# Two reorderings of VectorE's queue in a four-layer attention kernel: cross-attention normalisation and local-attention shares

## The chip, the cores and the metric

One core of one Trainium2 chip runs the whole program. The metric is device time in microseconds; a run's time is that of one launch, and the median of the runs counts. Engines are named as the profile names them: PE is TensorE (PEld its weight loads), DVE is VectorE, ACT is ScalarE, POOL is GpSimd, SP is SyncE. All operands are fp32.

## The reference, cut to what matters

Sixteen batches of 256 tokens by 256 features pass through four layers, each a cross attention on a context of 77 tokens and a feed-forward part. Six stages follow each other: L0, L1x (the second cross attention), L1f (the local attention, two layers a and b), L2x, L2f, L3. The change touches L1x and L1f.

```python
# L1x: one head of 256
x = x + softmax(Q(layernorm(x)) @ K(ctx).T / 16) @ V(ctx)
# L1f, both layers, on h = layernorm(x):
qkv = shift_token(h) @ wqkv              # 8 heads of 64
q, k = rotary(l2norm(q) * qs, l2norm(k) * ksc)
sim = where(mask, -big, 8 * q @ k.T)     # blocks of 128 tokens, one block back
o = softmax(sim) @ v
z = h + o @ wo
n = (s - mean(s)) / sqrt(var(s) + eps) * g + b,  s = shift_token(z)
a, g = split(n @ w1 + b1);  h = z + (a * gelu(g)) @ w2 + b2
# after layer b:  x = x + h
```

## The kernel before, in words

All sixteen batches stay on the chip in the tile `X` (seen as `XR[:, i, x]`: round i, stream x). Each engine has its own program, written out by hand, and runs it strictly in order; semaphores (class `Link`) say when a result is ready and when a PSUM bank is free again. Each stage runs eight rounds, and in each round two batches: stream 0 (here the following stream) with PSUM banks 0 to 3 and stream 1 (the leading stream) with banks 4 to 7. The leading stream runs ahead by the length of a "head".

The order within an engine is set by `by_turns` (L238): every piece of work is a Python generator, a `yield` ends a turn, and each turn takes the following stream's piece first, then the leading stream's. Where a `yield` stands therefore decides what stands in front of what in the queue of that engine. No planner decides anything; the DMA queues are not touched by the change.

**Normalisation** (class `Front`). `ln_stats` (L349 to L354, DVE) takes mean and variance of a batch, `ln_power` (L368, POOL) raises the variance to the power -1/2, `ln_apply` (L361, DVE) writes the tile `h`. PE then transposes `h` (L377 in L1x, L2353 in L1f).

**L1x** (`single`, stream functions from L890). PE order of a round, where 1 is the leading stream: scores of 1 (L956); transposes of h of 0 (L377), keys of 0 (L934); transposes of the probabilities of 1 (L963); queries (L942) and values (L947) of 0; output of 1 (L970); scores of 0 (L956), transposes of the context of 1 (L927); L963 of 0; L377 and L934 of 1 for the next round; L970 of 0; L942 and L947 of 1. DVE takes the row maxima (`dve_tail`, L1028, L1030), for which ACT waits with the exponentials (L994), the reciprocal of the sums (L1033), the addition to X (L1038), the bias of the values (L1022) and the normalisation (`dve_head`).

**L1f** (`local`, stream functions from L2296). A head of 14 turns and a tail of 7 per layer. Head: `dve_head` begins layer a with the normalisation; ACT copies the transposed h (L2497, L2498), PE projects q, k, v (L2361), ACT copies and squares (L2503, L2505, L2508), POOL forms the rotary part (L2570) and a power (L2574), DVE applies the rotary tables (L2601 to L2617); PE transposes q and k (L2373) and computes scores for query block 0 (L2384) and block 1 (L2393). In turn 9 DVE masks block 0 and takes its maxima (L2637, L2643), in turn 10 block 1; ACT's exponentials (L2521) follow in the same turns. In turns 11 and 12 DVE forms the shares, that is, it divides the exponentials by their sums (L2647, L2649), block 0 and then block 1; PE transposes them (L2409, the `turn` function, in turns 11 and 12) and multiplies by v (L2419). Tail: output projection (L2448), shift (L2457, L2459), second normalisation (L2661 to L2676, POOL L2583), its transposes (L2466), then in tail turns 4 to 6 six chunks of the gated product: PE L2475, ACT's gelu (L2552, with a table load), DVE's product (L2685), last L2486 and the additions (L2690 to L2698).

The leading stream's head turns 9 to 12 fall beside the following stream's tail turns 2 to 5. This place is called the crossing below; it occurs for the leading stream's layer b in each of eight rounds and for its next layer a in seven.

## Time and profile before

| | us |
|---|---|
| runs | 4917.89, 4903.54, 4918.16; median 4917.89 |
| the profiled execution's own time | 4926.24 |
| its span | 4924.4 |
| L1x within the span | 1078 to 1259 |
| L1f within the span | 1259 to 3089 |
| L0, before them; L2x, L2f and L3, behind them | 0 to 1078; 3089 to 4924 |

PE is busy for 84% of the span, PEld 61%, DVE 53%, ACT 38%, POOL 19%. Busy shares are averages over six stages with different limits, so what the change is worth is to be read from the two stages alone: which wait ends last before PE's next instruction, and at which clock PE then runs. In a timeline row the bracket tells how long the engine stood idle and whose work released it; the granted clock is a fraction of PE's full speed of 2.4 GHz.

### The profile page before, as it was taken

The page shows a single profiled execution, that of the slowest core. Times are in us where ns is not written, and L with a number is a line of the kernel's source. Part 1 is how long each engine was busy: PE and PEld are TensorE (multiplying, and loading weights), DVE is VectorE, ACT ScalarE, POOL GpSimd, SP SyncE. Part 2 cuts the span into 40 slices and gives each one's busy share as a digit, 9 for nine tenths or more (in the row PEclk, how much of TensorE's full clock was granted, in tenths as well). Part 3 has the DMA queues.
Part 4 walks back from the last instruction along what each step waited for, and adds up shares of the span by engine and source line. Part 5 has one row for each costly group of instructions (what it writes and reads, how often), then busy time and mean ns, then how long its engine had stood idle before and what let it go on. Part 6 is the DMA issues. An engine that isn't in the chain of part 4 may idle for free.

```text
span 4924.4 us, 65649 instructions
## 1 busy us (share of the span) xinstructions
PE 4149.3 (84%) x24740; PEld 2991.3 (61%) x24740; DVE 2611.7 (53%) x6085; ACT 1867.7 (38%) x3931; POOL 952.9 (19%) x806
## 2 busy tenths in 40 slices
PE   5999999977788888888888888788688788599997
PEld 3777777756555555555665556455455565486665
DVE  2899999863445544444545454577533355421113
ACT  1566666542344444444444443122233233112221
POOL 0333333320222222222222221000000000140004
PEclk7999999988899988999999998777799999599998
DMA  3000000020000000000000000100000102111113
GB/s 109 2 2 2 2 2 2 1 78 8 1 1 1 1 1 1 1 1 1 1 1 1 1 1 1 64 5 4 1 1 1 56 5 80 42 70 47 46 46 114
DMA packets 73909, 98.74 MB, mean 20 GB/s; under 512 B 8044, under 2 KB 62336, under 8 KB 73472
## 3 DMA queue, kind: packets, MB, share of 16 engines
q1 hardware_dynamic: 63648, 74.08, 4.6%
q0 software_dynamic: 6144, 16.79, 1.1%
q8 instruction: 204, 3.34, 0.3%
q10 hardware_dynamic: 3808, 3.67, 0.2%
q14 instruction: 105, 0.86, 0.1%
HBM read 63.31 MB, written 31.20 MB: 19 GB/s over the span
## 4 chain that ended last, share of the span: by engine, by line
PE 53%; DVE 26%; issue 11%; ACT 6%; POOL 3%; DMA 1%; SPq 1%; DVEq 0%; POOLq 0%; ACTq 0%; another core or an unknown queue 0%
PE psum L2475 8%; PE psum L2361 8%; PE psum L1490 5%; PE psum L2486 4%; DVE arena L2113 3%; DVE arena L764 3%; PE psum L1505 2%; DVE arena L2122 2%; ACT arena L2521 2%; PE psum L2448 2%; PE psum L596 2%; PE psum L518 2%; PE psum L1462 1%; DVE arena L756 1%; PE psum L2409 1%
## 5 line engine op out<-in xcount | busy, mean ns | idle before, releaser
L2475 PE MATMUL psum<-arena 128*128 128x256 f32 (+1 forms) x1536 | 414.2, 432 | 34.6 <-ACT arena L2543 34.6
L2361 PE MATMUL psum<-arena,hT 128*128 128x512 f32 x768 | 386.0, 657 | 42.8 <-ACT hT L2498 42.8
L2475 PEld LDWEIGHTS psum<-arena 128*128 128x128 f32 (+1 forms) x1536 | 315.6, 210 | 132.5 <-ACT arena L2543 45.8
L368 POOL TENSOR_TENSOR rstd<-variance,minus_half 128x2 f32<-128x2 f32 x128 | 91.0, 711 | 1351.4 <-DVE variance L354 1351.4
L2054 POOL TENSOR_TENSOR arena<-arena 128x1024 f32<-128x1024 f32 x128 | 281.1, 2211 | 362.1 <-ACT arena L1973 184.7
L2361 PEld LDWEIGHTS psum<-arena,hT 128*128 128x128 f32 x768 | 157.4, 212 | 230.6 <-issue 181.4
L2685 DVE SCALAR_TENSOR_TENSOR arena<-psum,cols,arena 128x256 f32<-128x256 f32 x192 | 92.1, 481 | 351.7 <-PE psum L2475 202.6
L2521 ACT ACTIVATE arena<-arena,small 128x256 f32<-128x256 f32 (+1 forms) x512 | 225.0, 442 | 137.2 <-DVE small L2643 137.2
L1490 PE MATMUL psum<-arena 128*128 x568 | 266.9, 592 | 0.0
L1898 PE MATMUL psum<-hT,arena 128*128 128x256 f32 x1024 | 242.1, 389 | 16.5 <-DVE arena L2080 16.5
L2570 POOL TENSOR_TENSOR arena<-arena 128x256 f32<-128x256 f32 x256 | 182.8, 739 | 284.4 <-ACT arena L2503 284.4
L2574 POOL TENSOR_TENSOR small<-small,minus_half 128x16 f32<-128x16 f32 x64 | 209.5, 3273 | 118.4 <-DVE small L2604 116.7
L1898 PEld LDWEIGHTS psum<-hT,arena 128*128 128x128 f32 x1024 | 192.8, 193 | 52.2 <-DVE arena L2080 22.9
L764 DVE RECIPROCAL arena<-psum 128x512 f32<-128x512 f32 x48 | 161.1, 3356 | 117.4 <-PE psum L542 117.4
L2122 DVE SCALAR_TENSOR_TENSOR arena<-arena,small 128x1024 f32<-128x1024 f32 x96 | 202.1, 2105 | 3.4
L2113 DVE SCALAR_TENSOR_TENSOR arena<-arena,small 128x1024 f32<-128x1024 f32 x128 | 191.5, 1496 | 11.1 <-ACT arena L1983 11.1
L2486 PE MATMUL psum<-arena 128*128 128x256 f32 (+1 forms) x768 | 191.4, 394 | 0.7 <-DVE arena L2685 0.7
L1778 DVE TENSOR_TENSOR arena<-psum,arena 128x512 f32<-128x512 f32 x71 | 49.1, 691 | 263.1 <-PE psum L1490 263.1
L2601 DVE TENSOR_REDUCE small<-arena 128x16 f32<-128x1024 f32 x64 | 77.9, 1217 | 204.5 <-ACT arena L2508 204.5
L518 PE MATMUL psum<-arena 32*77 32x256 f32 x1536 | 131.3, 409 | 47.0 <-DVE arena L756 22.5
L537 PE MATMUL psum<-arena 77*32 77x256 f32 x1536 | 134.1, 418 | 39.6 <-ACT arena L652 16.7
L2486 PEld LDWEIGHTS psum<-arena 128*128 128x128 f32 (+1 forms) x768 | 135.2, 189 | 48.7 <-issue 35.5
(307 smaller groups left out, 8945.8 us busy)
## 6 DMA issues: line engine op xcount, KB each, us to landing
arena<-L_sorted SPq DMA_DIRECT2D x71, 128.0 KB, 2.1
L_sorted_out<-arena SPq DMA_DIRECT2D x71, 128.0 KB, 1.7
L_sorted<-arena SPq DMA_DIRECT2D x17, 512.0 KB, 6.9
arena<-in_ctx SPq DMA_DIRECT2D x64, 77.0 KB
arena<-in_L3f_g SPq DMA_DIRECT2D x9, 512.0 KB, 7.3
arena<-in_L3f_u SPq DMA_DIRECT2D x9, 512.0 KB, 8.0
arena<-in_L3f_d SPq DMA_DIRECT2D x9, 512.0 KB, 8.6
out<-X SPq DMA_DIRECT2D x16, 256.0 KB, 2.6
```

The costliest lines, as they stand in the source:

```text
L518: pe.matmul(psum[0:S2, c0 + r, e * TOK:(e + 1) * TOK], Kd[g, c, e, :], QT[g, c, :], start=True, stop=False)
L764: dve.reciprocal(rden.rearrange("p a b -> p (a b)"), bank(c0 + 1)).then_inc(Bb.free, 1)
L1490: ins = pe.matmul(bank(b), slotsT[t % 2][:, k, :], arena[:, bass.ds(at + (q * KD + k) * FF3, FF3)], start=k == 0, stop=k == KD - 1)
L1898: ins = pe.matmul(psum[:, b, q * TOK:(q + 1) * TOK], wt[n][:, k, m * P:(m + 1) * P], hT[:, k, :], start=k == 0, stop=k == KD - 1)
L2054: pool.tensor_tensor(S[hh], x, y, ALU.add).then_inc(S_l.ready, 1)
L2113: dve.scalar_tensor_tensor(E[hh % 2], S[hh].rearrange("p a b -> p (a b)"), thr[:, j, hh:hh + 1], E[hh % 2], ALU.is_ge, ALU.mult).then_inc( ...
L2122: dve.scalar_tensor_tensor(G[j], E[hh % 2], rz[:, j, hh:hh + 1], G[j], ALU.mult, ALU.add, accum_out=left[:, j, 0:1] if last else None).the ...
L2361: ins = pe.matmul(bank(c0 + c), hT[:, k, j * P:(j + 1) * P], wt["wqkv"][:, k, c * INNER:(c + 1) * INNER], start=k == 0, stop=k == KD - 1)
L2475: ins = pe.matmul(psum[0:M, c0 + c, 0:TOK], wt["w1"][:, k, at + m * P:at + m * P + M], hsT[:, k, :], start=k == 0, stop=k == KD - 1)
L2486: ins = pe.matmul(psum[:, c0, j * D:(j + 1) * D], hid[0:M, m, j * P:(j + 1) * P], wt["w2"][0:M, m, :], start=m == 0, stop=m == NHC - 1)
L2521: ins = act.activation(Pj[j][:, hh, :], Pj[j][:, hh, :], ACT.Exp, scale=QK_SCALE, bias=nmax[:, j, hh:hh + 1], accum_out=den[:, j, hh:hh + 1])
L2574: pool.tensor_tensor(rn[:, j, :], ssq[:, j, :], minus_half[:, 0:2 * WH], ALU.pow).then_inc(rn_l.ready, 1)
```

## The change

**L1x.** The turn-wise DVE and POOL programs are replaced by lists written out. DVE normalises both streams' first batches ahead of everything. Then per round: maxima, sums and *then the normalisation of the next batch* of stream 1, the values of 0, the addition of 1, and the same for 0. One step counter is used for the whole stage instead of one per round. POOL does the powers in the same order. PE, ACT and SP keep their programs.

**L1f.** The `yield` behind the maxima of block 1 is gone and one is added at the head's end, so that the shares of block 0 are formed in the turn of block 1's maxima, and those of block 1 one turn ahead too. The normalisation of layer a is done in the head only for the first round; for the others it is done in tail turn 3 of layer b, with a bank wait loosened by `later=3` (the tile h is free by then), and its power on POOL in the same turn.

```diff
@@ L1x @@
-            def pool_head(pool, i):
+            def pool_norm(pool, i):
                 f.ln_power(pool, s, i)
...
-            def dve_head(dve, i):
+            def dve_norm(dve, i):
                 f.ln_stats(dve, s, i, steps[0], XR[:, i, x])
                 f.ln_apply(dve, s, i, XR[:, i, x])
...
         def dve(dve):
             steps[0] = step = Steps()
             begin(dve, s)
-            halves_first(pair, "dve", dve)
+            dve.wait_ge(loaded["base"], LOADS["base"])
+            one, zero = pair[1], pair[0]
+            last = nb // 2 - 1
+            one["norm"](dve, 0)
+            zero["norm"](dve, 0)
+            one["values"](dve, 0)
+            for i in range(nb // 2):
+                one["maxima"](dve, i)
+                one["sums"](dve, i)
+                if i < last:
+                    one["norm"](dve, i + 1)
+                zero["values"](dve, i)
+                one["add"](dve, i)
+                zero["maxima"](dve, i)
+                zero["sums"](dve, i)
+                if i < last:
+                    zero["norm"](dve, i + 1)
+                zero["add"](dve, i)
+                if i < last:
+                    one["values"](dve, i + 1)
@@ L1f, pool_head and pool_tail @@
-                if l == "a":
+                if l == "a" and i == 0:
                     f.ln_power(pool, s, i)
...
                 pool.tensor_tensor(rs, var, minus_half[:, 0:NT], ALU.pow).then_inc(rs_l.ready, 1)
-                for _ in range(6):
+                yield
+                if l == "b" and i + 1 < nb // 2:
+                    f.ln_power(pool, s, i + 1)
+                for _ in range(5):
                     yield
@@ L1f, dve_head @@
-                if l == "a":
+                if l == "a" and i == 0:
...
                     dve.tensor_scalar(nmax[:, j, :], mx[:, j, :], -QK_SCALE, None, ALU.mult).then_inc(nmax_l.ready, 1)
-                    yield
+                    if j == 0:
+                        yield
                 for j in range(NT):
...
                     yield
+                yield
                 yield
                 yield
@@ L1f, dve_tail, tail turn 3 @@
                 yield
+                if l == "b" and i + 1 < nb // 2:
+                    f.ln_stats(dve, s, i + 1, step, XR[:, i + 1, x])
+                    f.ln_apply(dve, s, i + 1, XR[:, i + 1, x], "Ta", later=3)
                 yield
```

In the rows below the changed file's lines of L1x are up to 10 lower and those of L1f 9 to 14 higher than before.

DVE in L1x, where one half round passes into the next: before. L1022 is the values' bias, L1028 and L1030 the maxima, L1033 the sums' reciprocal, L1038 the addition; the number in `h1` or `h0` is the stream.

```order
L349 BN_STATS stats0<-X 128x6 x2
L352 BN_AGGR moments0<-stats0 128x2 x2
L354 TENSOR_SCALAR variance0<-moments0 128x2
L361 TENSOR_SCALAR h0<-X,moments0,rstd0 128x256 x2
L1028 TENSOR_REDUCE small<-psum 128x2
L1030 TENSOR_SCALAR small<-small 128x2
L1033 RECIPROCAL small<-small 128x2
L1022 TENSOR_TENSOR arena<-psum,rows 77x256
L1038 SCALAR_TENSOR_TENSOR X<-psum,small,X 128x256 x2
L1042 MEMSET pad 128x1
```

The same place of the changed kernel (L1013 bias, L1018 and L1020 maxima, L1024 reciprocal, L1030 addition):

```order
L1018 TENSOR_REDUCE small<-psum 128x2
L1020 TENSOR_SCALAR small<-small 128x2
L1024 RECIPROCAL small<-small 128x2
L349 BN_STATS stats0<-X 128x6 x2
L352 BN_AGGR moments0<-stats0 128x2 x2
L354 TENSOR_SCALAR variance0<-moments0 128x2
L361 TENSOR_SCALAR h0<-X,moments0,rstd0 128x256 x2
L1030 SCALAR_TENSOR_TENSOR X<-psum,small,X 128x256 x2
L1034 MEMSET pad 128x1
L1013 TENSOR_TENSOR arena<-psum,rows 77x256
```

The normalisation of a stream's next batch has moved behind that stream's own maxima and reciprocal; it stood in front of the other stream's maxima.

DVE in L1f at a crossing, from the end of block 1's maxima (L2643): before. L2685 is the other stream's gated product.

```order
L2643 TENSOR_SCALAR small<-small 128x8
L2685 SCALAR_TENSOR_TENSOR arena<-psum,cols,arena 128x256 x2
L2647 RECIPROCAL small<-small 128x8
L2649 TENSOR_TENSOR arena<-arena,small 128x1024
L2685 SCALAR_TENSOR_TENSOR arena<-psum,cols,arena 128x256 x2
L2647 RECIPROCAL small<-small 128x8
L2649 TENSOR_TENSOR arena<-arena,small 128x2048
L2685 SCALAR_TENSOR_TENSOR arena<-psum,cols,arena 128x256
```

The changed kernel (L2652 end of the maxima, L2657 and L2659 the shares, L2699 the gated product):

```order
L2652 TENSOR_SCALAR small<-small 128x8
L2657 RECIPROCAL small<-small 128x8
L2659 TENSOR_TENSOR arena<-arena,small 128x1024
L2699 SCALAR_TENSOR_TENSOR arena<-psum,cols,arena 128x256 x2
L2657 RECIPROCAL small<-small 128x8
L2659 TENSOR_TENSOR arena<-arena,small 128x2048
L2699 SCALAR_TENSOR_TENSOR arena<-psum,cols,arena 128x256 x3
```

Block 0's shares now stand ahead of the first two products of the other stream, and block 1's ahead of the next two.

DVE in L1f at the crossing beside a tail b, between the leading stream's maxima of block 0 (ending in L2643) and of block 1: before.

```order
L2637 ISA small 128x1
L2643 TENSOR_SCALAR small<-small 128x8
L2635 MEMSET pad 128x1
L2637 ISA arena,small<-psum,consts 128x256
L2637 ISA small 128x1
```

The changed kernel (L2652 ends block 0's maxima):

```order
L2652 TENSOR_SCALAR small<-small 128x8
L349 BN_STATS stats0<-X 128x6 x2
L352 BN_AGGR moments0<-stats0 128x2 x2
L354 TENSOR_SCALAR variance0<-moments0 128x2
L361 TENSOR_SCALAR h0<-X,moments0,rstd0 128x256 x2
L2644 MEMSET pad 128x1
```

The following stream's normalisation for the next round now stands between the leading stream's two blocks of maxima.

## Rows read from the trace of the kernel before

**Rows 1.** The page, busy time (share) and instructions of each engine.

```profile
PE 4149.3 (84%) x24740; PEld 2991.3 (61%) x24740; DVE 2611.7 (53%) x6085; ACT 1867.7 (38%) x3931; POOL 952.9 (19%) x806
```

**Rows 2.** Windows of both stages: length; busy us (instructions) per engine; PE clock; DMA.

```profile
1078.00:1259.30 181.30, 132.26 (x640) 110.93 (x640) 57.59 (x218) 51.55 (x177) 10.43 (x15) 0.80 0.16 56
...
1259.30:3089.00 1829.70, 1531.52 (x7872) 1070.70 (x7872) 897.50 (x2516) 784.19 (x2019) 424.13 (x368) 0.90 0.00 1
```

**Rows 3.** Waits of PE in the second cross attention: us, times, longest.

```profile
PE psum L377 <- DVE h L361: 26.5, 14, 2.3
...
PE psum L927 <- DMA arena<-in_ctx: 7.4, 1, 7.4
```

**Rows 4.** Timeline of its round, PE and DVE: start, us, engine, line [idle <-releaser].

```profile
1180.13 1.12 PE L956 MATMUL psum<-arena 128*128 128x77 f32 x8
...
1180.44 0.74 DVE L349 BATCH_NORM_STATS2 stats<-X 128x6 f32<-128x256 f32 x2
...
1182.48 0.73 DVE L361 TENSOR_SCALAR h<-X,moments,rstd 128x256 f32<-128x256 f32 x2 [0.81 <-POOL rstd L368]
...
1183.36 0.63 PE L377 MATMUL psum<-consts,h 128*128 128x128 f32 x4 [2.11 <-DVE h L361]
...
1184.67 0.39 PE L963 MATMUL psum<-consts,arena 128*77 128x128 f32 x2
...
1191.01 0.45 PE L963 MATMUL psum<-consts,arena 128*77 128x128 f32 x2 [1.36 <-ACT arena L994]
...
1193.03 1.08 PE L377 MATMUL psum<-consts,h 128*128 128x128 f32 x4 [1.58 <-DVE h L361]
```

**Rows 5.** Windows, as Rows 2: six rounds of that stage; its slow part.

```profile
1115.07:1244.98 129.91, 99.45 (x482) 83.42 (x480) 44.29 (x169) 38.49 (x132) 8.34 (x12) 0.82 0.03 8
...
1192.90:1199.40 6.50, 6.37 (x21) 5.65 (x22) 0.99 (x4) 1.14 (x3) 0.00 (x0) 0.50 0.01 3
```

**Rows 6.** Waits of PE in one round of the local stage.

```profile
PE psum L2409 <- DVE arena L2649: 7.9, 4, 2.0
```

**Rows 7.** Timeline where probabilities meet the other stream's gate products, as Rows 4.

```profile
2066.39 1.00 ACT L2543 ACTIVATE arena<-psum,cols 128x256 f32<-128x256 f32 x2
...
2066.82 0.17 DVE L2643 TENSOR_SCALAR small<-small 128x8 f32<-128x8 f32 x1
...
2067.44 6.63 PE L2475 MATMUL psum<-arena 128*128 128x256 f32 x16 [2.23 <-ACT arena L2543]
...
2072.63 0.84 ACT L2552 ACTIVATE arena<-psum,cols 128x256 f32<-128x256 f32 x2
...
2074.73 1.23 DVE L2649 TENSOR_TENSOR arena<-arena,small 128x1024 f32<-128x1024 f32 x1
...
2076.02 1.29 PE L2409 MATMUL psum<-consts,arena 128*128 128x128 f32 x8 [1.95 <-DVE arena L2649]
...
2077.10 5.15 PE L2475 MATMUL psum<-arena 128*128 128x256 f32 x16
...
2085.26 2.00 PE L2409 MATMUL psum<-consts,arena 128*128 128x128 f32 x16 [1.99 <-DVE arena L2649]
```

**Rows 8.** Window, as Rows 2, inside the stretch of Rows 7.

```profile
2076.90:2080.10 3.20, 3.20 (x10) 2.58 (x10) 0.00 (x0) 1.48 (x3) 0.00 (x0) 0.50 0.00 0
```

**Rows 9.** Timeline of PE around the normalisation, three places in one round.

```profile
1991.07 0.63 PE L2353 MATMUL psum<-consts,h 128*128 128x128 f32 x4 [1.38 <-DVE h L361]
...
1992.68 5.32 PE L2361 MATMUL psum<-arena,hT 128*128 128x512 f32 x12
...
2022.71 1.16 PE L2384 MATMUL psum<-arena 64*128 64x128 f32 x16 [0.83 <-ACT arena L2516]
...
2029.75 2.07 PE L2361 MATMUL psum<-arena,hT 128*128 128x512 f32 x2 [2.80 <-ACT hT L2498]
...
2134.12 1.16 PE L2384 MATMUL psum<-arena 64*128 64x128 f32 x16 [0.83 <-ACT arena L2516]
...
2142.92 8.15 PE L2361 MATMUL psum<-arena,hT 128*128 128x512 f32 x12 [2.80 <-ACT hT L2498]
```

More of the change, by code:

```diff
@@ L1001, in act_tail, with dve_values, dve_maxima @@
                 yield
-            def pool_head(pool, i):
+            def pool_norm(pool, i):
                 f.ln_power(pool, s, i)
-                yield
-                yield
-                yield
-            def pool_tail(pool, i):
-                yield
-                yield
-                yield
-            def dve_head(dve, i):
+            def dve_norm(dve, i):
                 f.ln_stats(dve, s, i, steps[0], XR[:, i, x])
                 f.ln_apply(dve, s, i, XR[:, i, x])
-                yield
-                yield
+            def dve_values(dve, i):
                 ready(dve, 1, i, "V")
                 dve.tensor_tensor(V, psum[0:S2, c0 + 1, 0:D], rows[0:S2, slice(*ROW_AT[s + "_bv"])], ALU.add).then_inc(b[1].free, 1)
-                yield
-            def dve_tail(dve, i):
+            def dve_maxima(dve, i):
                 step = steps[0]
@@ L1030, in dve_tail, with dve_sums, dve_add @@
                 dve.tensor_scalar(nmax, mx, -D ** -0.5, None, ALU.mult).then_inc(nl.ready, 1)
-                yield
+            def dve_sums(dve, i):
                 dve.wait_ge(El.ready, El.n(s, i) + 1)
                 dve.reciprocal(rden, den).then_inc(b[2].free, 1)
-                yield
+            def dve_add(dve, i):
                 taken(dve, 2, i, "S")
@@ L1042, in dve_tail @@
                 dve.memset(pad[:, x:x + 1], 0.0).then_inc(updated, 1)
-                yield
             return dict(sync_first=sync_first, sync_next=sync_next, pe_head=pe_head, pe_tail=pe_tail,
-                        act_head=act_head, act_tail=act_tail, pool_head=pool_head, pool_tail=pool_tail,
-                        dve_head=dve_head, dve_tail=dve_tail)
+                        act_head=act_head, act_tail=act_tail, pool_norm=pool_norm, norm=dve_norm, values=dve_values,
+                        maxima=dve_maxima, sums=dve_sums, add=dve_add)
         pair = [stream(x) for x in range(2)]
@@ L1076, in pool @@
             begin(pool, s)
-            halves_first(pair, "pool", pool)
-            for i, more in rounds(pool):
-                halves(pair, "pool", pool, i, more)
+            pool.wait_ge(loaded["base"], LOADS["base"])
+            for i in range(nb // 2):
+                pair[1]["pool_norm"](pool, i)
+                pair[0]["pool_norm"](pool, i)
         def dve(dve):
@@ L1083, in dve @@
             begin(dve, s)
-            halves_first(pair, "dve", dve)
+            dve.wait_ge(loaded["base"], LOADS["base"])
[4 more added lines that the diff above has]
+            one["values"](dve, 0)
+            for i in range(nb // 2):
+                one["maxima"](dve, i)
[11 more added lines that the diff above has]
+                    one["values"](dve, i + 1)
             dve.wait_ge(dve_steps, step.done)
             dve.sem_clear(dve_steps)
-            for i, more in rounds(dve):
-                steps[0] = step = Steps()
-                halves(pair, "dve", dve, i, more)
-                dve.wait_ge(dve_steps, step.done)
-                dve.sem_clear(dve_steps)
         return dict(sync=sp, tensor=pe, scalar=act, gpsimd=pool, vector=dve)
@@ L2643, in dve_head @@
                     dve.tensor_scalar(nmax[:, j, :], mx[:, j, :], -QK_SCALE, None, ALU.mult).then_inc(nmax_l.ready, 1)
-                    yield
+                    if j == 0:
+                        yield
                 for j in range(NT):
```

## The prediction

> **What bounds the kernel now.** The page comes first: PE is busy for 84% of the span and no other engine for more than 53% [rows 1]. Time is won only where PE stops standing idle or runs at its higher clock. The windows of the two touched stages follow: L1x takes 181.3 us at a mean clock of 0.80, with PE busy for 132.3 us; L1f takes 1829.7 us at 0.90, with 1531.5 us busy [rows 2]. Both stages have idle time and half-clock time. Then I asked for whom PE waits.
>
> In L1x it waits 26.5 us, in 14 waits, for DVE's normalised h, and once 7.4 us for a context that a DMA brings early in the stage [rows 3]. The timeline of one round shows why. PE's scores start at 1180.13 and end 1.12 us later; DVE then normalises stream 0 (1180.44 to 1183.21, a round trip to POOL included), and PE's transposes of it start only at 1183.36, after 2.11 us idle. In the other half PE waits 1.36 us for the exponentials and 1.58 us for h of stream 1 [rows 4]. Behind these two waits lie 6.5 us at clock 0.50, the 1.2 GHz level, with PE busy for 6.37 us of them; six rounds took 129.9 us, so a round is 21.65 us [rows 5].
>
> In L1f one round has four waits of PE on the shares (L2649), 7.9 us in all [rows 6]. Two of them stand in each crossing: PE finishes the gate products of the other stream at 2074.07 and waits 1.95 us for block 0's shares, and later 1.99 us for block 1's. DVE began block 0's shares at 2074.7, behind its two products, though it had finished the maxima at 2067.0 and ACT had finished block 0's exponentials before 2066.39, when it turned to L2543. The two products had waited for ACT's gelu, which started only at 2072.63 [rows 7]. Shortly after the first wait PE runs 3.2 us at clock 0.50 again [rows 8].
>
> **The change part by part.** Durations are those of the one profiled execution, 4926.24 us by itself (span 4924.4). It lies 8.3 us above the median of 4917.89.
>
> *L1x, waits.* With h made ahead, the transposes follow the scores at once. PE then needs the exponentials of stream 1: from the end of DVE's normalisation (1183.21) to L963 (1184.67) it took 1.5 us [rows 4], and L377 and L934 fill about 1.3 us of the time from the scores' end to there, so some 0.4 us of the 2.11 stay. The 1.36 us for the exponentials stay (the maxima come behind the same addition as before); the 1.58 go. That is 1.7 + 1.6 = 3.3 us a round.
>
> *L1x, clock.* The change does not say what the clock does, so I bound it: nothing is gained, or all of the 6.37 us of half-clock work shrinks by half, 3.2 us a round. I take the upper end, as the fall came behind two waits close together (1.36 and 1.58), and one of them goes, while the single wait of 2.11 us in the first half had no fall behind it: L963 at 1184.67 still runs at the full rate, 0.39 us against 0.45 later [rows 4]. A round becomes 21.65 - 6.5 = 15.1 us. Six rounds give 39 us, the partial rounds at both ends 4 us, together **43 us**. What was won before the DMA's context arrives is lost in that wait, so I count nothing there. The reset of the step counter that disappears each round is too short for any row; I take 0, as PE does not wait for it.
>
> By the Trainium skill, page "TensorE: Matmul & The Clock Gate", section "Part 4: PE-mode transpose", transposes do not count as busy PE in the way matmuls do. In the new order the 1.36 us wait is flanked by transposes (L927, L963, L377), so by that rule the fall would come in every round all the same, and L1x would give about 24 us rather than 43. The 2.11 us idle of the trace is followed by transposes too and had no fall, which speaks against the rule mattering at this length.
>
> *L1f, shares.* Block 0's shares now start at 2067.0 and are ready some 6 us before PE wants them; their cover is ACT's block 1 exponentials and PE's gate products. Block 1's start behind the two products, about 2074.6, and take about 2.5 us, twice block 0's 1.23 as the tile is twice as large; PE wants them after L2409 (to 2075.15), sixteen gate products (half of 6.63 us at the full rate) and L2419, not before 2079. Both waits go: 1.95 + 1.99 = 3.94 us in each of 15 crossings, 59.1 us [rows 7]. The total for the four waits of a round, 7.9, says that both crossings look alike [rows 6]. Where the following stream is in its head the shares of block 1 move ahead of rotary work that waits for ACT anyway; PE does not wait there, so I take 0.
>
> *L1f, clock.* The slow 3.2 us begin within a microsecond behind the first of these waits [rows 7, 8]. Bounds: nothing, or half of 3.2. Without the wait PE works from 2067.44 on with no gap, so I take 1.6 us a crossing, 24 us.
>
> *L1f, the normalisation between two maxima.* At the seven crossings beside a tail b, DVE does 2.8 us of normalisation before block 1's maxima [rows 4]. Queued behind it on DVE are those maxima, on ACT block 1's exponentials and behind them the gelu, for which PE's third gate product needs its bank. The gelu moves from 2072.63 to about 2075.4 and DVE's product to 2076.4 at the latest, while PE would be ready at 2075.15 [rows 7]. This costs between 0 (if DVE's own slack covers it) and 1.3 us; I take 0.8, the order of events being certain, and 7 x 0.8 = 5.6 us. In the leading stream's tail b the same work, and its power put ahead of the rotary work on POOL, falls in a stretch where DVE waits for ACT's squares, so I take 0.
>
> *L1f, the normalisation that leaves the head.* At a round's start PE waited 1.38 us for h. In the other place the stretch from L2384 to L2361 took 8.80 us (2134.12 to 2142.92) with the normalisation in DVE's queue and 7.04 us (2022.71 to 2029.75) in the layer without it, 1.76 more [rows 9]. Both go, 3.1 us in seven rounds, 22 us. Late next is ACT's copy of h behind its exponentials (2.80 us), which stays.
>
> Sum of L1f: 59.1 + 24 - 5.6 + 22 = **99.5 us**. With L1x, 142.5 us: 4926.2 - 142.5 = 4783.7, and 8.3 less as a median, **4775 us**.
>
> **The rivals.**
> - *The clock falls as often as before.* The waits go, the slow stretches stay: 19.5 us less from L1x and 24 us less from L1f, 4819 us. For it: stretches at 0.50 follow other waits too, such as the 6.5 us in L1x [rows 5]. Chance 0.20; the skill's rule on transposes, named above, would be part of it.
> - *The normalisation eats its crossings.* If gelu and product come so late that the seven crossings gain nothing of their 5.5 us, 33 us more are lost than I took, 4808 us. Against it: PE has 6.6 us of gate work as cover [rows 7]. Chance 0.08.
> - *More of the clock comes back.* The projections behind the 2.80 us wait took 8.15 us where the same twelve took 5.32 elsewhere [rows 9]. If they ran fast in both layers of eight rounds, 16 x 2.8 = 45 us go too, 4730 us. Against it: the 2.80 us wait stays. Chance 0.06.
> - *Every gain is taken up by another wait* (ACT's gelu and copies, or the change not moving what PE waits for): 4918 us. Against it: the order of DVE really changes and PE's next needs are ready in the rows. Chance 0.04.
> - *Slower: DVE stands at the shares.* DVE is strictly in order, and at the crossing both share steps now stand ahead of the products that free PE's banks. If it had to wait there for a whole block of exponentials each time (up to 5.2 us, from L2543's end at 2067.4 to the gelu at 2072.63), a crossing would lose 10.4 us in place of 3.9. That is 15 x 6.5 = 97 us more, with no clock gain: 4926 - 43 - 22 + 97 = 4958, 4950 as a median. It turns the sign once a crossing grows by more than 65 / 15 = 4.3 us. Against it: block 0's exponentials were done before DVE's maxima, and block 1's before the gelu that DVE had to wait for anyway [rows 7]. Chance 0.02.
>
> **How the numbers follow.** My forecast has a chance of 0.60 and by the bounds of its terms a range of its own of 4750 to 4800. The range of 8 in 10 takes in the two rivals with less gain and the side of the larger one: 4735 to 4830. A measurement of this kernel can tell 0.3%, some 15 us, from no change. Faster by more is every case but two: 0.94; no change 0.04; slower 0.02.
>
> **What would show it.** In the changed profile: L1x about 138 us long at a clock near 0.95, with no wait of L377 on L361 behind the first round and L963's wait on L994 kept; the round of L1f about 212 us against 225.3; no wait of the shares' transposes (L2409 before) on DVE at the crossings; the 2.80 us wait for the copy of h still there; exponentials of block 1 at the tail-b crossings starting 2 to 3 us later against their hs transposes. I am wrong if PE's waits at the crossings only change their releaser from DVE's shares to ACT's gelu, or if the clock of L1x stays near 0.80.

## The result, and the profile after

| | before | after |
|---|---|---|
| median, us (lowest to highest, 4 runs each) | 4918.02 (4903.54 to 4924.41) | 4766.12 (4757.78 to 4769.67) |
| the profiled execution's own time; its span | 4926.24; 4924.4 | 4769.67; 4767.8 |
| L1x ends at | 1259.2 | 1219.7 |
| L1f ends at (its length) | 3087.1 (1827.9) | 2921.3 (1701.7) |
| the rest, L2x to L3 | 1837.3 | 1846.5 |

The ratio is 0.9693 with an interval of 0.9668 to 0.9718, 152 us less; forecast was 4775 with a range of 4735 to 4830. The spans differ by 156.6 us: 39.5 in L1x (forecast 43), 126.2 in L1f (forecast 99.5), and 9.2 lost again in stages that the change does not touch (forecast 0). A stage's end is the last addition to X in it.

The page, as [rows 1]:

```profile
PE 4086.3 (86%) x24740; PEld 2956.6 (62%) x24740; DVE 2609.4 (55%) x6085; ACT 1863.7 (39%) x3931; POOL 978.8 (21%) x806
```

The instruction counts are the same; PE is 63 us less busy for the same work, at a mean granted clock of 0.915 against 0.905. The windows of L1x and L1f, as [rows 2], then one round of L1f (from an addition of stream 0 to the next):

```profile
1074.80:1219.80 145.00, 115.65 (x640) 98.51 (x640) 60.22 (x224) 50.74 (x177) 11.16 (x16) 0.87 0.21 73
1219.80:2922.00 1702.20, 1472.59 (x7872) 1040.98 (x7872) 893.11 (x2508) 781.05 (x2019) 449.58 (x368) 0.93 0.00 1
...
1897.12:2105.34 208.22, 182.71 (x986) 129.12 (x985) 111.29 (x313) 97.28 (x252) 56.36 (x46) 0.94 0.00 1
```

The same round of the kernel before, in the execution read for the prediction:

```profile
1987.53:2212.81 225.28, 190.65 (x986) 133.11 (x985) 111.69 (x312) 97.71 (x252) 53.04 (x46) 0.91 0.00 1
```

A round is 17.06 us shorter. PE's busy time gives 7.9 of that, its idle time 9.1. The prediction's own terms say 3.2 and 10.2 for such a round (idle: 7.9 for shares and 3.1 for h less 0.8 for the gelu). So the waits went nearly as forecast, and the surplus is clock. How much of it belongs to the change, a second execution of the kernel before answers below.

**L1x.** PE's waits in the stage, as [rows 3]:

```profile
PE psum L963 <- ACT arena L994: 9.7, 7, 1.5
PE psum L927 <- DMA arena<-in_ctx: 9.4, 1, 9.4
PE psum L927 <- DMA arena<-in_L1x_wv: 9.1, 1, 9.1
PE psum L970 <- ACT arena L999: 0.5, 1, 0.5
```

The 26.5 us for h are gone, L963's wait on L994 is what it was (9.7 us, 7 times), and the two DMA waits are 3.1 us longer together (7.4 to 9.4 and 8.0 to 9.1). Two windows of one round each, from the values' bias of one to the next:

```profile
1146.78:1161.12 14.34, 12.85 (x82) 11.01 (x80) 7.47 (x28) 6.31 (x22) 1.40 (x2) 1.00 0.05 13
1189.81:1207.48 17.67, 16.18 (x82) 13.79 (x80) 7.55 (x28) 6.31 (x22) 1.40 (x2) 0.81 0.04 10
```

Seven rounds have the 1.37 us wait. Behind five of these waits PE stays at full clock, as in the first window; behind two, the first and the sixth, it falls, as in the second window. PE's timeline around the 1.37 us wait, in the first and in the second:

```profile
1154.19 0.30 PE L927 MATMUL psum<-consts,arena 77*128 77x77 f32 x2
1155.85 0.44 PE L963 MATMUL psum<-consts,arena 128*77 128x128 f32 x2 [1.37 <-ACT arena L994]
1156.13 0.60 PE L377 MATMUL psum<-consts,h 128*128 128x128 f32 x4
...
1197.22 0.30 PE L927 MATMUL psum<-consts,arena 77*128 77x77 f32 x2
1198.89 0.71 PE L963 MATMUL psum<-consts,arena 128*77 128x128 f32 x2 [1.37 <-ACT arena L994]
1199.39 1.06 PE L377 MATMUL psum<-consts,h 128*128 128x128 f32 x4
```

Same order, same wait, same transposes on either side (L927, L963, L377): L377 takes 0.60 us once and 1.06 the other time. The wait alone does not decide whether the clock falls. In the kernel before, the 2.11 us wait for h shows the same: behind it the queries L942 ran at full rate in the round of [rows 4] (second line), but not in another round of the same execution.

```profile
1161.96 3.68 PE L942 MATMUL psum<-hT,arena 128*128 128x256 f32 x8
...
1184.94 1.99 PE L942 MATMUL psum<-hT,arena 128*128 128x256 f32 x8
```

**L1f.** PE's waits in that round, all of 0.7 us and more, as [rows 6]:

```profile
PE psum L2367 <- ACT hT L2504: 5.6, 2, 2.8
PE psum L2481 <- ACT arena L2549: 5.5, 2, 3.2
PE psum L2399 <- DVE small L2646: 3.2, 4, 1.1
PE psum L2472 <- DVE arena L2687: 2.8, 2, 1.4
PE psum L2379 <- DVE arena L2626: 2.2, 2, 1.1
PE psum L2425 <- ACT arena L2535: 2.0, 2, 1.0
PE psum L2463 <- DVE arena L2672: 1.8, 4, 0.7
PE psum L2390 <- ACT arena L2522: 1.7, 2, 0.8
PE psum L2481 <- ACT arena L2558: 0.7, 1, 0.7
```

No wait for shares and none for h is left; the copy of h (2.8 us, twice) stays. A crossing beside a tail a, as [rows 7] (L2652 maxima, L2659 shares, L2558 gelu, L2415 transposes of shares, L2481 gate products):

```profile
1973.95 1.23 DVE L2659 TENSOR_TENSOR arena<-arena,small 128x1024 f32<-128x1024 f32 x1
...
1979.63 0.84 ACT L2558 ACTIVATE arena<-psum,cols 128x256 f32<-128x256 f32 x2
...
1981.01 1.04 PE L2415 MATMUL psum<-consts,arena 128*128 128x128 f32 x8
...
1981.84 2.29 DVE L2659 TENSOR_TENSOR arena<-arena,small 128x2048 f32<-128x2048 f32 x1
1981.88 3.62 PE L2481 MATMUL psum<-arena 128*128 128x256 f32 x16
...
1986.45 2.00 PE L2415 MATMUL psum<-consts,arena 128*128 128x128 f32 x16
```

Block 0's shares are ready 5.8 us before PE wants them, block 1's 2.3 us before. Neither transpose has a bracket, and the sixteen gate products take 3.62 us in place of 5.15. A crossing beside a tail b, where the normalisation stands between the two maxima:

```profile
2076.13 0.73 DVE L361 TENSOR_SCALAR h<-X,moments,rstd 128x256 f32<-128x256 f32 x2 [0.81 <-POOL rstd L368]
...
2080.00 0.51 ACT L2527 ACTIVATE arena<-arena,small 128x256 f32<-128x256 f32 x1 [1.69 <-DVE small L2652]
...
2085.88 3.72 PE L2481 MATMUL psum<-arena 128*128 128x256 f32 x16 [0.67 <-ACT arena L2558]
```

ACT stands 1.69 us for block 1's maxima, the gelu comes later by about that, and PE waits 0.67 us for it: the price that the prediction put at 0.8. Against their hs transposes the exponentials of block 1 start 1.8 us later than before (7.74 us behind them, 5.95 before); 2 to 3 us were forecast.

### The profile page after: what moved, and what is told of

It is laid out like the page before. It is cut to its first block, busy times and chain, and to the rows that moved or that the text cites. A ratio compares the mean times of both kernels' runs of the same rounds, so it can differ in the third digit from the quotient of the medians.

```text
span 4767.8 us, 65642 instructions
## 1 busy us (share of the span) xinstructions
PE 4086.3 (86%) x24740; PEld 2956.6 (62%) x24740; DVE 2609.4 (55%) x6085; ACT 1863.7 (39%) x3931; POOL 978.8 (21%) x806
## 4 chain that ended last, share of the span: by engine, by line
PE 54%; DVE 24%; issue 12%; ACT 6%; POOL 3%; SPq 1%; DMA 1%; DVEq 0%; POOLq 0%; ACTq 0%; another core or an unknown queue 0%
PE psum L2367 8%; PE psum L2481 7%; PE psum L1496 5%; PE psum L2492 4%; DVE arena L2119 3%; DVE arena L764 3%; PE psum L1511 3%; DVE arena L2128 2%; PE psum L2454 2%; ACT arena L2527 2%; PE psum L596 2%; PE psum L1468 2%; PE psum L518 2%; PE psum L537 2%; PE psum L542 1%
## 5 line engine op out<-in xcount | busy, mean ns | idle before, releaser
L2481 PE MATMUL psum<-arena 128*128 128x256 f32 (+1 forms) x1536 | 391.3, 415 | 47.1 <-ACT arena L2549 42.4
L2367 PE MATMUL psum<-arena,hT 128*128 128x512 f32 x768 | 367.3, 631 | 42.8 <-ACT hT L2504 42.8
L2481 PEld LDWEIGHTS psum<-arena 128*128 128x128 f32 (+1 forms) x1536 | 297.6, 198 | 137.3 <-ACT arena L2549 51.4
L2576 POOL TENSOR_TENSOR arena<-arena 128x256 f32<-128x256 f32 x256 | 208.2, 841 | 338.2 <-ACT arena L2509 338.2
L2699 DVE SCALAR_TENSOR_TENSOR arena<-psum,cols,arena 128x256 f32<-128x256 f32 x192 | 91.4, 480 | 256.9 <-PE psum L2481 128.5
L2492 PE MATMUL psum<-arena 128*128 128x256 f32 (+1 forms) x768 | 191.4, 394 | 0.7 <-DVE arena L2699 0.7
L2589 POOL TENSOR_TENSOR small<-small,minus_half 128x2 f32<-128x2 f32 x32 | 22.3, 697 | 748.6 <-DVE small L2684 748.6
L1606 ACT ACTIVATE arena<-psum 128x512 f32<-128x512 f32 x71 | 42.5, 599 | 315.0 <-PE psum L1496 315.0
```

Source lines behind the costliest of these rows:

```text
L2367: ins = pe.matmul(bank(c0 + c), hT[:, k, j * P:(j + 1) * P], wt["wqkv"][:, k, c * INNER:(c + 1) * INNER], start=k == 0, stop=k == KD - 1)
L2481: ins = pe.matmul(psum[0:M, c0 + c, 0:TOK], wt["w1"][:, k, at + m * P:at + m * P + M], hsT[:, k, :], start=k == 0, stop=k == KD - 1)
L2492: ins = pe.matmul(psum[:, c0, j * D:(j + 1) * D], hid[0:M, m, j * P:(j + 1) * P], wt["w2"][0:M, m, :], start=m == 0, stop=m == NHC - 1)
```

## The experiments

Lines are those of each kernel, so the shares' transposes are L2409 or L2415, and so on.

### The parts alone

`e1_l1x_only` is the kernel before with the new L1x; `e2_shares_only` has only the shares' turns moved, `e3_norm_only` only the normalisation ahead, `e4_l1f_both` both edits of L1f and the old L1x.

```diff
@@ e2: dve_head @@
-                    yield
+                    if j == 0:
+                        yield
...
+                yield
@@ e3: dve_head, dve_tail (pool alike) @@
-                if l == "a":
+                if l == "a" and i == 0:
...
+                if l == "b" and i + 1 < nb // 2:
+                    f.ln_stats(dve, s, i + 1, step, XR[:, i + 1, x])
+                    f.ln_apply(dve, s, i + 1, XR[:, i + 1, x], "Ta", later=3)
```

> Only the second cross attention's new VectorE and GpSimd lists; the local attention as before. If its gain is its own, 40 us of the 152 belong to it (it became 39.5 us shorter in the changed kernel's trace): 4878 us, rounds of 14.3 us with now and then one of 17.6. If the half-clock stretches depend on what follows or on chance, only the two waits go: 4894 us.

> Only the shares a turn ahead in the local attention. If the two waits of each crossing and the half-clock stretch behind them are the main part: 15 x 5.6 = 84 us less, 4834 us, a round of 225.3 - 11.2 = 214 us. If only the waits count: 59 us less, 4859 us. The projections behind the wait for the copy of h should keep 8.2 us if their faster run comes from the normalisation, and go to about 7 us if the clock's phase does it.

> Only the next batch's normalisation in layer b's tail; the shares stay behind the other stream's products. If the parts are coupled, the 2.7 us put between the maxima push exponentials, gelu, products and with them both shares back by 2.3 us at seven crossings, and of the 22 us won about 6 are left: 4912 us, with waits of PE on the shares of about 4 us there. If they are independent: 22 us less, 4896 us.

> Both changes in the local attention, the cross attention as before. The local stage should take 1702 us as in the changed kernel, 126 us less: with 9 us lost in untouched stages 4801 us, with nothing lost there 4792 us. If the losses in untouched stages come from when each stage starts, the lengths of L2x to L3 differ by some us from kernel to kernel among these four with no order in it.

| kernel | median, us | ratio to before (interval) | L1x ends at | L1f, us |
|---|---|---|---|---|
| before, run beside these four | 4905.45 (15 runs) | 1 | | |
| e1 | 4876.20 | 0.992 (0.9885 to 0.9955) | 1219.7 | 1800.6 |
| e2 | 4806.38 | 0.9782 (0.9747 to 0.9817) | 1259.5 | 1706.1 |
| e3 | 4908.81 | 0.999 (0.9969 to 1.0011) | 1264.5 | 1806.4 |
| e4 | 4803.12 | 0.9776 (0.9741 to 0.981) | 1253.2 | 1703.7 |

The new L1x ends where it did in the whole change; over all the kernels run, its end lies between 1214.0 and 1220.4 us, that of the old one between 1253.2 and 1264.5. e1's clock also falls behind two of its waits, this time in the first two rounds (17.6 us each), and the other rounds take 14.34 us. The shares alone give nearly all of L1f's gain, and more than either expectation (4806 us; 4834 and 4859 were named). The normalisation alone gives nothing, and on top of the shares 2.4 us (1706.1 to 1703.7), in one profile each, which the medians (4806.38 and 4803.12, intervals overlapping) do not tell from nothing. The waits of e3's round tell why it gives nothing alone:

```profile
PE psum L2409 <- DVE arena L2652: 9.8, 4, 3.9
```

Before it was 7.9, longest 2.0 [rows 6]: the wait for h is gone, and DVE, which now normalises between the maxima, is that much later at the shares. PE's idle time of e3's round is 35.8 us, and 36.1 in the unchanged kernel of g1 below. Behind e2's shares the same edit takes 2.2 us of idle time out of a mean round (27.7 to 25.5): with the shares ahead the normalisation does free idle time. PE's busy time rises by 1.2 us at once (181.5 to 182.7).

A surprise was e1. Its L1f has the code of before, but is 27.3 us shorter (1800.6 against 1827.9).

### The unchanged kernel again, and the shares one at a time

`g1_before_again` is the kernel before without any change. `g2_share0_only` puts only block 0's shares into the turn of block 1's maxima, `g3_share1_only` leaves these and brings only block 1's shares a turn forward.

```diff
@@ g2: dve_head @@
                 nmax_l.ready, 1)
-                    yield
+                    if j == 0:
+                        yield
...
                 share_l.ready, 1)
                     yield
+                    if j == 0:
+                        yield
@@ g3: dve_head @@
                 share_l.ready, 1)
-                    yield
+                    if j == 1:
+                        yield
+                yield
```

> The kernel before, unchanged, for a second profile of the same program. If its rounds in the local stage can settle at two lengths, as the one with only the cross attention changed suggests, this profile shows 225.3 us again with 41 us at half clock, or 221.9 us with about 31 us. If the first trace was the only pattern, every round is 225.3 us and the kernel-to-kernel differences come from the edits.

> The kernel before with only block 0's shares a turn ahead. By the waits: 1.95 us of each crossing go and the half-clock stretch behind this wait, 1.6 us: 15 x 3.55 = 53 us, 4855 us against about 4908. The 1.99 us wait for block 1's shares stays. If moving block 0 only lets PE meet block 1's shares earlier, the wait for them grows and the gain is smaller: 4880 us.

> The kernel before with only block 1's shares a turn ahead; block 0's stay behind the two products. The 1.95 us wait and its half-clock stretch stay, the 1.99 us go: 15 x 2 = 30 us, 4878 us. If the clock settles on round lengths rather than on single waits, the gain differs from 30 us by one or more steps of 27 us over the stage.

One round of L1f of g1, g2 and g3 (one window row from each, as the round shown of before):

```profile
1975.63:2197.50 221.87, 185.74 (x986) 131.17 (x985) 111.36 (x312) 97.68 (x252) 53.05 (x46) 0.93 0.00 1
```

```profile
1960.84:2176.06 215.22, 183.56 (x986) 129.28 (x985) 111.71 (x313) 97.40 (x252) 53.03 (x46) 0.94 0.00 1
```

```profile
1967.26:2185.72 218.46, 188.13 (x986) 132.31 (x985) 111.53 (x313) 97.56 (x252) 56.35 (x46) 0.92 0.00 1
```

The unchanged kernel has rounds of two lengths. In the execution read for the prediction all rounds took 225.28 us at a clock of 0.91; in g1 they take 221.87 at 0.93 (221.65 to 221.84 at first), with PE 4.9 us less busy and 1.5 us more idle. Over the stage that is 27.2 us (1827.9 against 1800.7). The times of the kernel before fit this only loosely: of the fifteen runs beside e1 to e4 nine lie between 4893.5 and 4910.0 us and six between 4922.1 and 4929.6, with none between, but seven of its other runs lie between 4911.1 and 4918.2. So two lengths are shown by two profiles, and the times do not show that there are only two. Nothing in the program chooses; which execution one happens to profile decides what the gain of a change seems to be.

The clock part of the surplus is of this kind too. Of the twelve projections behind the wait for the copy of h, which took 8.15 us in [rows 9] and take 7.12 in the changed kernel, g1 has this row, without any change (first line), and e2, with the shares moved and the normalisation where it was, the other:

```profile
2017.84 7.11 PE L2361 MATMUL psum<-arena,hT 128*128 128x512 f32 x12 [2.80 <-ACT hT L2498]
...
2190.28 5.42 PE L2361 MATMUL psum<-arena,hT 128*128 128x512 f32 x12 [2.80 <-ACT hT L2498]
```

In other rounds of e2 they take 7.11 to 7.73 us. The normalisation is not needed for their faster run, then, nor is the change.

Against the shorter form, block 0's shares ahead give L1f 41.0 us (1759.7), block 1's 21.8 us (1778.9), both 94.6 us (1706.1), 32 us more than the two added. The medians agree in order: 0.9895 (0.9858 to 0.9931), 0.9931 (0.9903 to 0.9959), and 0.9782 for both. They are 4866 and 4884 us, where the waits and their stretch gave 4855 and 4878. Each alone takes away just its own two waits of the four; the ones left are

```profile
PE psum L2409 <- DVE arena L2650: 4.0, 2, 2.0
```

in g2 (PE's four took 8.2 us in g1), and in g3

```profile
PE psum L2409 <- DVE arena L2649: 3.9, 2, 1.9
```

g2's round above is 6.65 us shorter than g1's, 4.2 of it waits for shares, and it is the shortest of three that repeat (215.2 to 217.8 us, mean 216.2, 5.7 less than g1's). g3's, the same in all rounds, is 3.4 us shorter, though 4.3 us of waits for shares are gone, and PE is 2.4 us *more* busy: part of what that wait was worth came back as half-clock time. With both edits the mean round falls by 12.7 us (e2's rounds do not settle; they take 208.1 to 211.4 us). Why both together give more than the two added was not tried further; in g2's and g3's mean rounds PE is 0.8 us less and 2.4 us more busy than in g1's, in e2's 4.2 us less, so that the surplus stands in the clock.

### Taking the next waits away

Three edits of the changed kernel, each aimed at a wait of its round. `e5_norm_later` moves stream 0's normalisation behind the second pair of products, so that it no longer stands between the maxima. `e6_hT_first` lets ACT copy the leading stream's transposed h ahead of the following stream's exponentials of block 0 (the 2.8 us wait). `e7_hs_first` brings stream 0's copy of the transposed hs (L2549) a turn forward, ahead of the same kind of exponentials (3.2 us). `e8_all_three` is all of them, `g4_hT_and_norm_later` e5 and e6 together.

```diff
@@ e5: dve_tail; stream 0's power on POOL three turns later @@
+                def ahead():
+                    if l == "b" and i + 1 < nb // 2:
+                        f.ln_stats(dve, s, i + 1, step, XR[:, i + 1, x])
+                        f.ln_apply(dve, s, i + 1, XR[:, i + 1, x], "Ta", later=3 if x else 1)
+                if x:
+                    ahead()
...
+                    if m == 3 and not x:
+                        ahead()
@@ e6: act_head, exponentials; copy taken out of the leading head @@
                 for j in range(NT):
+                    if j == 0 and not x:
+                        if l == "a":
+                            pair[1]["act_copy_h"](act, i, "b")
+                        elif i + 1 < nb // 2:
+                            pair[1]["act_copy_h"](act, i + 1, "a")
@@ e7: act_tail @@
                 yield
-                yield
+                if x:
+                    yield
...
                 ins.then_inc(b[1].free, 1)
+                if not x:
+                    yield
                 yield
```

> The changed kernel, but stream 0's normalisation in layer b's tail stands behind the fourth gated product and its power likewise, no longer between the leading stream's two blocks of maxima. If that place costs what it showed (PE waits 0.67 us for the gelu and up to 0.9 us more for the copy in front of the gate products), 7 x 0.7 to 1.6 us go: 4755 to 4761 us. If the clock takes up what small waits give, the round stays at 208.2 us: 4766 us.

> The changed kernel, but ACT copies the leading stream's transposed h ahead of the following stream's exponentials of block 0. In 15 places PE waits 2.80 us for that copy and then runs the projections at half clock for 3.5 us. If that wait bounds the stretch: 15 x 2.8 = 42 us less, with the clock staying up 26 us more: 4700 to 4725 us. If the copies of q, k and v behind the exponentials are next, PE only waits there: 4766 us or little less.

> The changed kernel, but ACT copies the following stream's second normalised tile ahead of the leading stream's exponentials of block 0. PE's 2.4 and 3.2 us waits in front of the gate products go. If the gelu behind the exponentials is the bound of the crossing, PE gets them back as a wait for the bank that the gelu frees: 15 x 0.5 to 1.2 us, 4748 to 4758 us. If PE's own work was the bound, all goes: 15 x 2.8 = 42 us, 4724 us.

> The three last edits together. If they act apart: the sum of their gains, 4690 to 4720 us. If a gain in one place of a round is given back by the clock in the other: about what the best of them gives alone.

> The copy of h first on ACT and stream 0's normalisation later, without the edit of the gate products' tile, which alone cost 23 us. If that edit hurts in company too: below all others, 4715 to 4730 us. If it hurts only while PE still waits for the copy of h: no better than these two together with it, 4738 us or more.

| kernel | median, us | ratio to before (interval) | L1f, us | mean round, us; PE busy; idle |
|---|---|---|---|---|
| after | 4766.12 | 0.9693 (0.9668 to 0.9718) | 1701.7 | 208.22; 182.71; 25.51 |
| e5 | 4758.23 | 0.9697 (0.9661 to 0.9733) | 1701.6 | 208.23; 183.55; 24.68 |
| e6 | 4750.50 | 0.9686 (0.9648 to 0.9724) | 1691.6 | 207.14; 180.98; 26.15 |
| e7 | 4789.21 | 0.9747 (0.9711 to 0.9783) | 1722.2 | 211.25; 184.08; 27.16 |
| e8 | 4737.79 | 0.9645 (0.9609 to 0.968) | 1681.2 | 205.22; 180.83; 24.38 |
| g4 | 4749.54 | 0.9668 (0.9633 to 0.9703) | 1689.6 | 207.12; 181.84; 25.29 |

The last column is the mean of the seven rounds between the eight additions of stream 1. Those of after and e5 are alike; those of e6 (206.1 to 207.7 us), g4 (206.2 to 207.5) and e8 (202.3 to 207.7) are not.

**e5** did what it was to do and gained nothing that its interval can tell from the changed kernel. The wait of L2481 for the gelu is gone from its round; PE is 0.8 us more busy, and the round is as long as before to 0.01 us. The 0.7 us went into half-clock time. The median lies in the range that was expected if the wait were worth its length (4755 to 4761), but L1f took 1701.6 us against 1701.7, so it is the other expectation that came true; the 8 us of the median are not L1f's.

**e6** lets PE start its projections without the 2.8 us wait, at full clock; the next wait stands a few instructions later:

```profile
1924.86 5.42 PE L2367 MATMUL psum<-arena,hT 128*128 128x512 f32 x12
1930.11 1.04 PE L2415 MATMUL psum<-consts,arena 128*128 128x128 f32 x8
1932.97 5.42 PE L2367 MATMUL psum<-arena,hT 128*128 128x512 f32 x12 [1.82 <-ACT arena L2514]
...
1946.55 1.09 PE L2379 MATMUL psum<-consts,arena 128*128 128x128 f32 x8 [2.22 <-DVE arena L2636]
```

ACT's copies of q, k and v now stand behind its exponentials (1.82 us), and the transposes of q and k wait 2.22 us for the rotary part, 1.1 before. So the 5.6 us of waits a round were not saved but moved: PE's idle time rose by 0.6 us a round (25.51 to 26.15), and what made the round shorter is 1.7 us less busy time, that is, clock. The stage is 10 us shorter (1691.6 against 1701.7) in one profile, that of the fastest of its four runs; the medians' intervals overlap, so the times do not show a gain. The 4700 to 4725 us that were expected if the wait bounded the stretch did not come.

**e7** made it slower, by 23 us in the medians. The intervals of the two ratios, each against its own runs of before, just overlap (0.9711 and 0.9718), but none of its four runs (4778.03 to 4792.23) reaches those of the changed kernel (4757.78 to 4769.67), and L1f is 20.5 us longer. Both expectations were of a gain. PE's timeline at the crossing beside a tail a:

```profile
1978.03 3.72 PE L2481 MATMUL psum<-arena 128*128 128x256 f32 x16
1981.87 1.09 PE L2415 MATMUL psum<-consts,arena 128*128 128x128 f32 x8
1986.12 5.41 PE L2481 MATMUL psum<-arena 128*128 128x256 f32 x16 [3.16 <-ACT arena L2561]
```

The first sixteen gate products start at once, where they waited 2.37 us in the changed kernel. But the third and fourth need banks that the gelu must empty, and the gelu stands behind the same exponentials as before: the wait is now 3.16 us in a later place, and the products behind it run at half clock (5.41 us where they took 3.62). A wait in front of ACT's exponentials was merely moved behind them.

**e8** has the lowest median of all versions, 4737.79 us, with all its runs (4730.52 to 4752.77) below all of the changed kernel's, though the intervals of the ratios overlap. Its L1f is 20.5 us shorter than the changed kernel's. Beside e5 and e6 (g4) the edit of e7 seems to gain, where alone it loses 23 us: 12 us in the medians, with intervals that overlap, and 8.4 us in L1f in one profile each. Why it should help in that company is only partly seen: over seven rounds PE's waits for the hs copy and the gelu (L2481) come to 33.5 us in e8 and 39.9 in g4. In one round, at the crossing beside a tail a, PE stands 1.90 us for the gelu, 3.16 in e7:

```profile
1967.79 4.96 PE L2481 MATMUL psum<-arena 128*128 128x256 f32 x16
1972.58 1.04 PE L2415 MATMUL psum<-consts,arena 128*128 128x128 f32 x8
1975.53 3.72 PE L2481 MATMUL psum<-arena 128*128 128x256 f32 x16 [1.90 <-ACT arena L2571]
```

Which of the two other edits lets the gelu come sooner was not tried by itself. The three edits do not simply add (4690 to 4720 us were named for that), nor is all given back (about 4750): 4737.79 lies between. g4 came out at 4749.54, as expected (4738 or more) if e7's edit hurts only while PE still waits for the copy of h.

## Why the prediction was right, and which steps were off

**L1x, waits: right.** Full-clock rounds are 14.35 us against the 15.1 forecast. Part of that is the 0.4 us expected to stay of the first wait: it is not there, PE has no wait at that L963.

**L1x, clock: the upper end was right on average.** It is not "no fall"; two of seven rounds still fall and take 17.6 us. The mean of the seven is 15.3 us, and the stage gave 39.5 us of the 43: six rounds 37.3 of 39, the two ends 2.2 of 4. The granted clock over the last 105 us is 0.93; over the whole stage it is 0.87, where 0.95 was named, and from 1078 on the stage took 141.8 us, where 138 were. One reason given for the upper end was a misreading: that the 2.11 us wait had no fall behind it holds for the round of [rows 4], not for the one at 1161.96 shown above. The change takes this wait away, so the misreading did not hurt the sum. By the Trainium skill, "TensorE: Matmul & The Clock Gate", "Part 4: PE-mode transpose", transposes do not count as busy PE as matmuls do. Taken as a rule for this wait, it let the fall come every round and the stage give 24 us; five rounds at full clock with that wait between transposes speak against it here. The prediction's own argument against it, the 2.11 us wait without a fall, carries less, since that wait had one in another round. That transposes have no weight at all in the two rounds that fall, these traces cannot show.

**L1f, shares and their clock: the places right, one size too small.** Both waits went at all crossings, with nothing in their place. From hs's transposes (L2472) to L2492 a crossing beside a tail a took 31.19 us and takes 25.38, 5.81 less; the prediction had 3.94 of waits and 1.6 of clock, 5.54. Beside a tail b it is 5.49 less, against 4.74. L1f as a whole gained 126.2 us against the execution that I read, and 99.0 against the shorter form of the same kernel, where 99.5 were forecast: 27 us of the surplus are the form of the execution, which none of the rows at hand could show. Against a round of g1 PE's idle time fell by 10.6 us (forecast 10.2) and its busy time by 3.0 (forecast 3.2). The two edits divide this otherwise than forecast, though. The shares alone gave 94.6 us against 83.1, and the step that was too small is the clock term of 24 us, which counted only the 3.2 us stretch behind the first wait [rows 8]: in e2's mean round PE is 8.5 us less idle than in g1's (forecast 7.9) and 4.2 us less busy (forecast 3.2), some 34 us over eight rounds.

**The normalisation between the maxima: right.** 0.67 us against 0.8. In e5, where it stands elsewhere, this wait is gone.

**The normalisation that leaves the head: wrong.** 22 us were forecast; with the 5.6 us lost at the crossings, a net of 16.4. The difference of e2 and e4 is 2.4 us in L1f, and 3 in the medians. The step took idle time in front of PE as time of the stage. Both places were freed: L2384 to L2361 takes 7.04 us in both layers. Over seven rounds e4's PE is 15.1 us less idle than e2's, close to the 16.4. The waits for h (17.6 us), for block maxima (4.1) and for the rotary part (2.2) went, those for the gelu (4.7) and for the shifted z (3.3) came. But PE is 8.3 us more busy, the same instructions at a lower clock (0.94 against 0.95), so that the seven rounds give 6.7 us; the other 4.3 were lost at the ends of the stage, most of it before the first addition, for which these traces show no cause.

**What cancelled.** The normalisation gave 14 us less than forecast, the stages behind cost 9.2 us, L1x 3.5; on the other side stand 27 us for the length of the rounds read, 11.5 us more from the shares, and 2 us by which L1f differs between e4 and the whole change. The total came out 9 us from its forecast for a median, closer than its parts, and that closeness is luck. The stages behind L1f run the same instructions in both kernels; among the profiles here their length ranges from 1832.2 to 1849.7 us, and the unchanged kernel had 1837.3 and, in g1, 1844.9, so 9 us there is no effect of the change that can be told from this spread.

**The rivals.** That the clock falls as often as before (4819) is out: 4766. That the normalisation eats its crossings (4808) is out: they gained 5.49 us. That more of the clock comes back (4730) is not borne out by the projections it named: 7.12 us behind a wait that stays, and 7.11 in g1 without the change. That DVE stands at the shares did not happen at the crossings, where the exponentials were ready at both share steps. In the following stream's head it does happen, 3.00 us twice a round in front of L2657, and PE does not wait there.

## What to carry to other kernels

Where an engine runs strictly in order, look for work that was ready long before its place in the queue, and ask of each such step whether something else stands behind it: the shares moved because nothing did; the normalisation, put between two maxima, had the exponentials and the gelu behind it, and gave nothing that the times can show, alone or with the shares out of its way. Price a removed wait as what the round loses, not as what the wait row says, since small ones are handed to the next wait or to half-clock time. And profile the unchanged kernel twice before reading a gain of half a per cent from a stage of many equal rounds.

## What the runs showed of the hardware that I had not expected

- **Equal rounds settle on a few lengths.** Every round of L1f in the execution first read took 225.28 us, in g1 221.87, with the same instructions, and in e3 221.87 again although its waits are others; g3 settled at 218.45, e7 at 211.6, and after, e4 and e5 at 208.2 (208.22, 208.19, 208.21) although e5 has 0.7 us less of waits. g2, e6, g4 and e8 go through three lengths in turn, and e2 does not settle. Between the two forms of the unchanged kernel, and between after and e5, what differs is the share of the round at half clock (0.91 against 0.93, 0.94 against 0.93). A gain smaller than the distance of two such lengths may vanish (e5). That one that crosses it may count for more than its waits (both shares together: 94.6 us, alone 41.0 and 21.8) fits these numbers, but what makes a round settle was not tested.
- **The same wait may or may not bring the half clock.** 1.37 us between the same instructions of L1x: a fall in two rounds of seven, for some 6.8 us (1198.9 to 1205.7 at 0.50). 2.80 us in front of the same twelve projections of L1f: 8.15 us, 7.11 and 5.42 for them, in three executions.
- **DVE and POOL slow each other.** In the leading stream's tail b, DVE's L361 beside POOL's rotary product took twice its time:

```profile
2009.95 0.69 POOL L368 TENSOR_TENSOR rstd<-variance,minus_half 128x2 f32<-128x2 f32 x1 [2.00 <-DVE variance L354]
2010.62 2.88 POOL L2576 TENSOR_TENSOR arena<-arena 128x256 f32<-128x256 f32 x4
```

```profile
2010.68 1.54 DVE L361 TENSOR_SCALAR h<-X,moments,rstd 128x256 f32<-128x256 f32 x2 [0.81 <-POOL rstd L368]
```

At 2076.13, with POOL idle beside it, the same instruction took 0.73 us. It cost nothing here, as PE waits for neither. The Trainium skill, "SBUF — State Buffer", section "SBUF: two separate sides", says that VectorE and GpSimd share a port pair, wanted by VectorE for an instruction in a two-port mode or with two SBUF inputs, and that one engine holds it for a whole instruction while the other is blocked. The doubled time agrees with a block of that kind; in which mode L361 ran, no trace here tells. In e6, where the order on ACT changed and nothing on DVE or POOL, DVE's busy time of a round rose from 111.29 to 115.59 us and POOL's from 56.36 to 62.31. The mean of POOL's rotary products of 128x256 rose from 0.84 to 1.05 us and that of DVE's of 128x512 from 0.69 to 0.89: an edit on one engine can slow two others by bringing their work side by side.
